# Transformer block, attention: the softmax sums of the last head group's first unit are inverted by way of a fold through DMA

## The diff under test

The number of folded units of a batch entry goes from 6 to 7. Unit 6 is folded, inverted by `invert` on 128 partitions of 16 and spread back by DMA; its reciprocal in place is gone. SyncE handles it after units 4 and 5 and before the loads of the output stage. Unit 7 stays as it was.

```diff
-    FOLDED = NPAIR - 2
+    FOLDED = NPAIR - 1
@@ SyncE, batch
                 for z in range(2):
                     invert_sums(b, NPAIR - 4 + z)
+                invert_sums(b, NPAIR - 2)
                 for s in range(NSLOT):
                     sp.wait_ge(stk_in[s], stk_count(b, s, NPAIR))
@@ VectorE, batch
-                for n in (NPAIR - 2, NPAIR - 1):
-                    o_recip(b, n, range(RPC))
+                invert(b, NPAIR - 2)
+                o_recip(b, NPAIR - 1, range(RPC))
@@ block_kernel
-    K.invd = nc.dram_tensor("invd", [H // 2 - 2, 4, 512], f32, kind="Internal").ap()
+    K.invd = nc.dram_tensor("invd", [H // 2 - 1, 4, 512], f32, kind="Internal").ap()
```

## The computation

```python
    kqv = (x @ Wqkv + bqkv).reshape(b, s, 3, NUM_HEADS, HEAD_SIZE)
    q, k, v = kqv[:, :, 0], kqv[:, :, 1], kqv[:, :, 2]
    scores = jnp.einsum('bsnh,btnh->bnst', k, q) / math.sqrt(HEAD_SIZE)
    scores = jnp.triu(scores) + -10000.0 * jnp.tril(ones, k=-1)
    attn = jax.nn.softmax(scores, axis=2)
    out = jnp.einsum('bnkq,bknh->bqnh', attn, v)
    return out.reshape(b, s, 512) @ Wo + bo
```

## Baseline

| | before |
|---|---|
| time, median of 3 | 2049.54 us |
| the profiled execution | 2053.49 us, span 2051.7 us |
| TensorE busy | 1823.6 us (89%) |
| VectorE busy | 1176.2 us (57%) |
| ScalarE busy | 844.1 us (41%) |
| GpSimd busy | 684.5 us (33%) |
| mean granted clock of TensorE | 0.961 |

### Its profile

The page is one execution under the profiler, slowest core; times in us unless marked ns, Lnnn a source line. Parts: engine busy times, 40 slices in busy tenths (PEclk is TensorE's granted clock), DMA queues, the critical chain, the costliest instruction groups (busy, mean ns, idle before and its releaser), DMA issues. The chain is left out here.

```text
span 2051.7 us, 34930 instructions
## 1 busy us (share of the span) xinstructions
PE 1823.6 (89%) x9955; PEld 1164.8 (57%) x9956; DVE 1176.2 (57%) x2943; ACT 844.1 (41%) x1406; POOL 684.5 (33%) x772
## 2 busy tenths in 40 slices
PE   5999989999999999999999956999999859999980
PEld 2655536555436555446555325777777648888760
DVE  7455566555565555564555438555555736665577
ACT  3255563255552455642555603222221224545441
POOL 3011134011152011260111244444445589540076
PEclk8999999999999999999999987999999979999995
DMA  7223413222414222322233142222221477654398
GB/s 247 63 63 73 115 33 97 56 62 63 115 57 105 62 54 62 104 67 67 63 73 73 33 166 102 92 93 92 97 98 62 144 255 257 210 169 153 133 369 307
DMA packets 117212, 236.31 MB, mean 115 GB/s; under 512 B 30737, under 2 KB 30737, under 8 KB 117057
## 3 DMA queue, kind: packets, MB, share of 16 engines
q1 hardware_dynamic: 101056, 181.99, 30.0%
q0 software_dynamic: 14848, 50.34, 7.2%
q10 hardware_dynamic: 1152, 2.10, 0.3%
HBM read 117.52 MB, written 66.31 MB: 90 GB/s over the span
## 5 line engine op out<-in xcount | busy, mean ns | idle before, releaser
L437 ACT ACTIVATE pr<-sc 128x1024 f32<-128x1024 f32 (+3 forms) x384 | 308.0, 811 | 234.8 <-PE sc L791 232.0
L334 POOL TENSOR_SCALAR_AFFINE_SELECT pr<-pr 128x256 f32<-128x256 f32 x256 | 105.4, 412 | 866.8 <-ACT pr L437 866.6
L811 PE MATMUL O<-pr,V 128*32 128x512 f32 (+3 forms) x3072 | 326.8, 499 | 15.3 <-ACT oD L449 15.3
L547 DVE CUSTOM_DVE_ANT_0 ring<-ring,mask 128x512 f32<-128x512 f32 (+3 forms) x512 | 243.4, 510 | 88.5 <-PE ring L766 85.3
L551 DVE TENSOR_REDUCE mx<-ring 128x1 f32<-128x512 f32 x256 | 173.1, 687 | 175.7 <-PE ring L766 174.4
L791 PEld LDWEIGHTS sc<-stk 128*128 128x128 f32 x768 | 114.8, 188 | 238.4 <-ACT pr L437 147.8
L791 PE MATMUL sc<-stk 128*128 128x512 f32 (+3 forms) x768 | 239.9, 394 | 0.9 <-ACT stk L426 0.9
L766 PE MATMUL ring<-stk 96*128 96x512 f32 (+3 forms) x768 | 200.6, 353 | 12.3 <-DMA stk<-st 6.3
L766 PEld LDWEIGHTS ring<-stk 96*128 96x128 f32 x768 | 134.2, 189 | 53.2 <-DVE mx L547 8.8
L534 DVE SCALAR_TENSOR_TENSOR st<-ring,bias,st 128x512 fp32r<-128x512 f32 x64 | 48.1, 751 | 166.3 <-ACT st L411 166.3
L1896 PE MATMUL ue<-wup_e,xhi_e 128*128 x316 | 126.6, 423 | 3.3 <-DVE xlo_e L1838 3.3
(11 more groups left out here) (295 smaller groups left out, 3730.5 us busy)
## 6 DMA issues: line engine op xcount, KB each, us to landing
stk<-st SPq DMA_DIRECT2D x384, 128.0 KB, 2.4
x_e<-xs SPq DMA_DIRECT2D x79, 256.0 KB, 2.6
ys<-y_e SPq DMA_DIRECT2D x79, 256.0 KB, 2.0
xt<-in_L_attn_x_dram SPq DMA_DIRECT2D x16, 512.0 KB, 6.2
st<-in_L_attn_x_dram SPq DMA_DIRECT2D x32, 256.0 KB, 2.7
x1d<-pr SPq DMA_DIRECT2D x32, 256.0 KB, 2.1
raw_e<-in_L_ffn_w_up_dram POOLq DMA_DIRECT2D x16, 512.0 KB, 4.9
raw_e<-in_L_ffn_w_down_dram POOLq DMA_DIRECT2D x16, 512.0 KB, 6.0
```

What stands on the lines that cost most here:

```text
L334: nc.gpsimd.affine_select(out=t, in_=t, compare_op=ALU.is_ge, fill=0.0, base=0, pattern=[[0, 2], [1, P]], channel_multiplier=-1).then_inc( ...
L437: nc.scalar.activation(pr[:, g % PRB, :, off:], sc[g % 2][:, :, off:], ACT.Exp, scale=SCALE).then_inc(exp_done, 1)
L547: last = nc.vector.tensor_tensor_reduce(out=o, in0=o, in1=K.mask[:, CH - w:CH], scale=1.0, scalar=MASKED, op0=ALU.add, op1=ALU.max, accum_ ...
L811: last = nc.tensor.matmul(O[row:row + 32, off:], V[:, col:col + DH], pr[:, g % PRB, e, off:], start=(i == 0), stop=(i == 4 * c + 3))
```

## Timing with the edit

The kernel now needs 0.95% more time.

| | before | after |
|---|---|---|
| time, median | 2050.14 us (4 runs, 2046.21 to 2050.82) | 2067.27 us (4 runs, 2065.78 to 2074.53) |
| profiled execution, its span | 2053.49 us, 2051.7 us | 2066.94 us, 2065.2 us |
| TensorE busy | 1823.6 us | 1824.4 us |
| VectorE busy | 1176.2 us | 1150.7 us |
| mean granted clock | 0.961 | 0.960 |

The ratio is 1.0095 with a 95% interval of 1.0068 to 1.0122: the kernel became slower by some 14 to 25 us, 17.1 us by the medians. TensorE has the same to do. Of VectorE's 25.5 us only 12.5 are work taken out: 16 reciprocals of 128x128 fewer (27.1 to 13.6 us) and four small ones more (5.8 to 6.8 us). Most of the rest is instructions that stayed and took less time, above all 24 casts behind the output tiles (22.1 to 13.1 us).

What follows compares the result with a forecast made beforehand. The chain from unit 6's copy to TensorE's output projection was taken to bound each batch end: 4 x (4.3 chain + 1.9 clock) = 25 us, giving 2074.5 us, 8 times in 10 within 2064 to 2081; slower 97%.

Steps and rivals of the forecast that it cites:

- That the delay isn't caught up: Output projection: TensorE is dense from its start, so a later start should delay all that follows.
- The rival: Output stage paced by loads and stores, later start caught up within eight tiles: about 2049 us; within 0.2% given 2%.
- The length of the chain: Unit 6's copy to first output tile, each batch end: DMA round replaces 3.39 us of reciprocals, 4.3 us later.
- The allowance: Half a microsecond to one of the fold-to-spread 5.00 us is VectorE busy with maxima, absent at the batch end.
- The clock: TensorE idles some 6 us at four ends; projection's first 4 us or so at half speed, losing about 1.9 us.
- upper figure of 2080 us: Whole kernel's time with both parts, the longer chain and the clock's fall, at their largest.
- The late loads: Output stage's loads, issued after the spreads, land about when the first tile is done and cost nothing more.
- VectorE's saving: Reciprocals taken off VectorE at batch ends: worth nothing, since unit 7's reciprocals wait for a later copy.

## Looking back

### Why the prediction was right, and where it was off

**The main cause.** The change put a round of three dependent DMA steps between ScalarE's copy of the sums and the first tile of the output projection, in place of 3.39 us of reciprocals. From the copy to the first tile it went from 4.9 to 8.3 us at each of the four batch ends, 13.65 us together; and TensorE, idle for 5.3 us there instead of 0.7 to 2.0 us, then ran part of its first tile at the lower clock (1.2 GHz) at four ends instead of two, 4 to 5 us more. Two comparisons show it. With the DMA round kept as dead work and the reciprocals back in the chain the kernel took 2053.4 us instead of 2067.3, beside 2050.1 for the kernel before. With TensorE kept at work through the idle time in both kernels the two took 2059.3 and 2045.9 us, 13.4 us apart, which is the chain's share.

**That the delay isn't caught up** in the output stage was right. TensorE ended attention 18.15 us later after the change, and its tiles behind the first stayed 3.87 us apart in both kernels. The rival, an output stage paced by its loads and stores (about 2049 us), is out. Of the 18.15 us the spans of the two traces kept 13.5, the medians 17.1; that difference is open.

**The length of the chain** was mis-sized: 4.3 us more an end was forecast, 3.4 us measured. The stretch from the issue of the fold to that of the spread was read from a fold in the middle of attention (5.00 us, less an allowance), where VectorE's reciprocal began 3.31 us after the fold's issue because maxima stood ahead of it. At the batch end it began after 1.86 us, and the whole stretch took 3.56 us. The allowance for this was half a microsecond to one; it should have been 1.4. The four ends together make that 3.5 us of the forecast 25.

Each hop of the round is short in bytes and long in time. The fold took 1.86 us and the write of 8 KB to DRAM 1.42 us, and the four spreads 3.38 us from the first issue on. The Trainium skill ("DMA: Bandwidth & Descriptors", "Anatomy of one DMA — SWDGE (gpsimd) path") puts about 2.0 us of fixed cost on a DMA, most of it the confirmation that the last byte has landed. It states this for the path through GpSimd. Of SyncE's transfers here the spreads agree, with 1.8 to 2.8 us from issue to landing (median 2.0); the write had a median of 1.4 us, less than the page's figure, and the measured time decides.

**The clock.** The prediction charged 1.9 us at each of four ends, 7.6 us, as if the kernel before had lost nothing there. What the changed kernel loses was right, 8.4 us. But the kernel before lost 3.5 us in the same place: its first tiles took 5.43 and 5.37 us at the second and third ends, against 3.67 at the first. The term failed as a difference: it measured 4.9 us by the traces and some 4 us by the runs. The prediction had looked at the first end of the kernel before, where the clock stayed up, and not at the second and third. Its upper figure of 2080 us, both parts at their largest, has no terms that give it: the chain's 4.9 us and the clock's 1.9 us at four ends make 2076.7. The Trainium skill ("TensorE: Matmul & The Clock Gate", "HAM oscillation — how this bites in real kernels") describes a kernel that waits for DMA again and again and begins each stretch of work behind a wait at the lower clock. The trace of the change agrees at its four ends, the fourth being the example: 0.82 over the fourth end's idle time, 0.60 over its first tile, 1.00 from there on.

**The late loads** were forecast to cost nothing, and in the changed kernel they don't, since TensorE's start is later too. In the kernel with the round kept as dead work, where TensorE started early and the loads still later, TensorE lost 1.3 us to them at the first end, and that kernel was 3.4 us slower than the one before.

**VectorE's saving** was forecast to be worth nothing, and the trace agrees. It lost 12.5 us of work, and its reciprocals of unit 7 still started when their copy was done (303.18, copy done at 303.15).

Together: 25 us forecast, 17.1 measured. Of the difference, 3.5 us are the chain's and 2.7 to 3.7 the clock's; the last one to two lie within what executions of a kernel differ by. That the time fell inside the stated range rests on the right mechanism, with both terms forecast too large.

### What to carry to other kernels

Fewer element operations are not a shorter chain: a round through DMA costs its full length where the next stage waits for it. It can pay off only where something else fills the time, as for the units in the middle of attention; no run here tried that. Before replacing a step on a chain, look at what the chain waits for next and how much idle time there is to win: here even leaving unit 6's inversion out was worth only about 1 us an end in the chain and 2.7 us in the time, because the last of GpSimd's masks came next. And take a price from a place with the same neighbours, and the cost of the clock from all places of the kind, in both kernels.

### What the runs showed of the hardware that wasn't expected

Idle times of equal length didn't have equal effect on the clock. In the kernel before, TensorE was idle for 1.92 us ahead of the first tile at the first end and for 1.91 us at the third; the tiles took 3.67 us (clock 1.00) and 5.37 us (0.67). At the second end the clock was already down ahead of a gap of 0.71 us, in a stretch with 1.54 us of TensorE's work in 2.20 us. It had fallen behind a wait of 1.41 us for ScalarE's copy; the same wait of 1.41 or 1.33 us at the other three ends left it up (the 24 matmuls behind it took 2.71 us there, 1.50 at the others). The first tiles of the first and third ends, and the windows ahead of the second and third:

```profile
304.68 3.67 PE L820 MATMUL ring<-wo_sb,oT 128*128 128x512 f32 x8 [1.92 <-POOL oT L344]
...
889.01 5.37 PE L820 MATMUL ring<-wo_sb,oT 128*128 128x512 f32 x8 [1.91 <-POOL oT L344]
...
594.00:596.20 2.20, 1.54 (x20) 0.64 (x12) 0.75 (x1) 0.60 (x2) 1.27 (x1) 0.50 0.00 0
...
887.00:889.00 2.00, 0.10 (x4) 0.02 (x1) 1.13 (x2) 1.18 (x2) 1.26 (x1) 1.00 0.00 0
```

So in this kernel a gap of 1.9 us cost 0 or 1.7 us, and what decides between them these rows don't show. With gaps of 5.3 us the first tile was slow at all four ends. In the two kernels that were kept at work right up to it, it was slow at no end.
